# Routed rows scattered two at a time, with a later zero fill and another order of the last half

### Which function is being tuned?

```python
# x: (4, 512, 256) float32
h = layernorm(x) * (1 + ca) + sa
q, k, v = h @ wq, h @ wk, h @ wv             # 32 query heads, 8 key/value heads, width 8
att = softmax(causal(q @ k.T / sqrt(8)))
x = x + ga * ((att @ v) @ wo)
h = layernorm(x) * (1 + cb) + sb             # 2048 rows of 256
scores = softmax(h @ gate_w.T)               # 16 experts in 4 groups; the best 2 groups stay
w, e = top_k(scores in those groups, 4); w = w / w.sum()
routed = sum over the 4 of w * swiglu(h @ up[e].T) @ down[e].T
shared = swiglu(h @ shared_up.T) @ shared_down.T
x = x + gb * (routed + shared)
```

### What does the change do?

GpSimd's zero fill of the padding rows, with the token numbers and the experts' first places, moves from behind half 0 to behind half 1. In the last half, the logits of batch 2 move behind one more group of weighted values, and VectorE's copy of that batch's turned rows moves into the middle of batch 1's choice. The shared expert's pieces stand in another order on TensorE, ScalarE and VectorE. Ahead of every second scatter of routed rows, GpSimd waits until all scatters issued so far have landed.

```diff
--- before.py
+++ after.py
@@ -730,8 +730,6 @@
                                     logits(1)
                                 if (n, g) == (8, 1):
                                     turn_rows2(2)
-                                if (n, g) == (9, 1):
-                                    logits(2)
 
                 def turn_rows2(m):
 
@@ -832,6 +830,7 @@
                 for u in range(HALVES):
                     half(u)
                 weigh_values(HALVES - 1, 8)
+                logits(2)
                 weigh_values(HALVES - 1, 9)
                 positions(1)
 
@@ -889,16 +888,16 @@
                 positions(2)
                 shared_up(0, 2)
                 shared_up(1, 0)
+                shared_up(1, 1)
                 project_last(0)
                 project_last(1)
-                shared_up(1, 1)
                 shared_up(1, 2)
+                shared_up(2, 0)
                 turn_rows2(B - 1)
-                shared_up(2, 0)
+                shared_up(2, 1)
                 logits(B - 1)
                 shared_down(0, 0)
                 shared_down(0, 1)
-                shared_up(2, 1)
                 positions(B - 1)
                 shared_up(2, 2)
                 shared_down(1, 0)
@@ -1136,9 +1135,9 @@
                 shared_silu(1, 2)
                 last_turned()
                 shared_silu(2, 0)
+                shared_silu(2, 1)
                 exponential(B - 1)
                 store(0)
-                shared_silu(2, 1)
                 shared_silu(2, 2)
                 store(1)
                 for k in range(3):
@@ -1303,7 +1302,7 @@
                             inverse_deviation(u // 2 - 1)
                         if u == HALVES - 1 and q == 1:
                             inverse_deviation(B - 2)
-                    if u == 0:
+                    if u == 1:
                         gp.wait_ge(s["counted"], 1)
                         gp.wait_ge(q_out[B - 1], 64 * PARTS)
                         nc.gpsimd.memset(fill[:, :], 0.0).then_inc(s["numbered"], 1)
@@ -1319,6 +1318,8 @@
                     for i in range(QT):
                         for k in range(TOPK):
                             t = m * QT + i
+                            if k % 2 == 0:
+                                above(gp, s["rows_out"], 16 * (TOPK * t + k))
                             gp.indirect_dma_start(x_rows, bass.IndirectOffsetOnAxis(ap=slots[:, t, k:k + 1], axis=0),
                                                   rows[:, t, :], None).then_inc(s["rows_out"], 16)
 
@@ -1490,7 +1491,7 @@
                     nc.vector.tensor_tensor(expd, lg, over(mx, E), ALU.subtract
                                             ).then_inc(s["misc_free"] if m < B - 1 else s["subtracted"], 1)
 
-                def choose(m):
+                def choose(m, between=None):
 
                     dve.wait_ge(s["exp_l"], m + 1)
                     step(nc.vector.tensor_reduce(total, expd, AX.X, ALU.add))
@@ -1504,6 +1505,8 @@
                     step(nc.vector.tensor_tensor(msk.rearrange("p t (g e) -> p t g e", g=G), by_group,
                                                  tmp[:, :, 0:G].unsqueeze(3).to_broadcast([P, QT, G, E // G]),
                                                  ALU.mult))
+                    if between:
+                        between()
 
 
                     for i in range(QT):
@@ -1636,8 +1639,7 @@
                 for i in range(QT):
                     scale_rows(dve, 2, i)
                 invert(u - 1)
-                choose(1)
-                turned_rows(2)
+                choose(1, lambda: turned_rows(2))
                 normalise(u - 1)
                 begin(2)
                 place(1)
@@ -1645,13 +1647,15 @@
                 shared_gated(0, 0)
                 shared_gated(0, 1)
                 place(2)
+                shared_gated(0, 2)
                 dve.wait_ge(y_in[1], 32 * B)
                 for q in range(QT):
                     nc.vector.reciprocal(Yp[1][:, q * P:q * P + P],
                                          Yp[1][:, q * P:q * P + P]).then_inc(s["inverted"], 1)
                 dve.wait_ge(s["inverted"], HALVES - 1 + QT)
                 normalise(u)
-                shared_gated(0, 2)
+                shared_gated(1, 0)
+                shared_gated(1, 1)
                 last_residual(0)
                 last_residual(1)
                 for i in range(QT):
@@ -1659,12 +1663,10 @@
                 norm_mean(dve, B - 1)
                 for i in range(QT):
                     centre(dve, B - 1, i)
-                shared_gated(1, 0)
                 dve.wait_ge(s["spread2"], B)
                 nc.vector.reciprocal(norm_rs[:, (B - 1) * QT:], norm_sd[:, (B - 1) * QT:]).then_inc(s["inverse_sd"], 1)
                 for i in range(QT):
                     scale_rows(dve, B - 1, i)
-                shared_gated(1, 1)
                 shared_gated(1, 2)
                 begin(B - 1)
                 choose(B - 1)
```

### What does the profiler show before the change?

One profiled execution on the slowest core, in us unless ns is written; L12 is line 12 of the kernel. 1 busy time (PEld: TensorE's weight loads), 2 busy tenths in 40 slices (PEclk: granted clock), 3 DMA queues, 4 the chain that ended last, 5 costly groups with the idle time before them and its releaser, 6 DMA issues.

```text
span 680.0 us, 11588 instructions
## 1 busy us (share of the span) xinstructions
PE 606.5 (89%) x3416; PEld 341.7 (50%) x3416; DVE 394.9 (58%) x736; ACT 312.2 (46%) x664; POOL 342.8 (50%) x450
## 2 busy tenths in 40 slices
PE   7978995999999999999989799979999999999920
PEld 5544432334443444344434455657777777677710
DVE  5768574487788888887796567113333333333317
ACT  3534574477576766776762042223333333333300
POOL 5017832435272626362657776416666665665630
PEclk8989698699999999999978799979999999999975
DMA  9787579382414141420124998526666666666667
GB/s 281 197 279 152 177 144 347 74 240 51 97 38 109 38 109 38 109 37 20 27 77 127 361 319 279 192 82 101 111 109 110 110 109 106 107 104 110 93 140 269
DMA packets 83688, 94.85 MB, mean 139 GB/s; under 512 B 12250, under 2 KB 76474, under 8 KB 83374
## 3 DMA queue, kind: packets, MB, share of 16 engines
q1 hardware_dynamic: 67006, 72.72, 38.7%
q0 software_dynamic: 14448, 19.31, 17.3%
q10 hardware_dynamic: 2176, 2.10, 0.9%
HBM read 48.03 MB, written 43.02 MB: 134 GB/s over the span
## 4 chain that ended last, share of the span: by engine, by line
PE 62%; DMA 12%; DVE 10%; ACT 6%; issue 4%; POOL 4%; SPq 2%; POOLq 0%; DVEq 0%; ACTq 0%
PE bank L930 13%; PE bank L948 9%; PE bank L678 9%; PE bank L667 7%; PE bank L645 4%; ACT arena L1085 4%; PE bank L865 3%; DMA y_inverse<-inverse 3%; PE bank L846 3%; DMA y_sum<-arena 3%; PE bank L918 2%; PE bank L648 2%; PE bank L939 2%; DVE negm L1393 2%; POOL arena L1207 2%
## 5 line engine op out<-in xcount | busy, mean ns | idle before, releaser
L1393 DVE TENSOR_REDUCE negm<-bank 128x2 f32<-128x1024 f32 (+3 forms) x176 | 192.5, 1119 | 63.1 <-PE bank L648 62.2
L1085 ACT ACTIVATE arena<-bank 128x512 f32<-128x512 f32 x320 | 181.3, 599 | 99.8 <-PE bank L667 93.7
L1328 POOL DMA_INDIRECT y_sum<-arena x79 | 123.3, 1560 | 96.0 <-DVE arena L1689 86.7
L1207 POOL TENSOR_SCALAR_AFFINE_SELECT arena<-arena 128x512 f32<-128x512 f32 x128 | 80.9, 646 | 121.7 <-ACT arena L1085 119.0
L667 PE MATMUL bank<-arena 75*128 75x512 bf16 x320 | 122.5, 402 | 8.9 <-ACT arena L1085 2.8
L930 PE MATMUL bank<-arena 128*128 x316 | 110.3, 472 | 0.3 <-issue 0.3
L678 PE MATMUL bank<-arena 128*9 128x512 f32 x640 | 89.9, 637 | 9.4 <-issue 7.7
L645 PE MATMUL bank<-arena 72*128 72x128 bf16 (+2 forms) x384 | 84.4, 281 | 4.6 <-DVE negm L1393 4.6
L648 PE MATMUL bank<-arena 118*128 118x128 bf16 x512 | 84.4, 227 | 2.6 <-DMA arena<-k_rows 2.6
L1158 ACT ACTIVATE arena<-bank 128x176 f32<-128x176 f32 x79 | 25.2, 319 | 130.2 <-PE bank L930 130.2
L667 PEld LDWEIGHTS bank<-arena 75*128 75x128 bf16 x320 | 31.0, 100 | 100.9 <-ACT arena L1085 84.3
(11 more groups left out here) (175 smaller groups left out, 617.5 us busy)
## 6 DMA issues: line engine op xcount, KB each, us to landing
arena<-x_rows SPq DMA_DIRECT2D x79, 136.5 KB, 2.5
arena<-q_rows SPq DMA_DIRECT2D x8, 1200.0 KB, 8.9
q_rows<-arena SPq DMA_DIRECT2D x24, 384.0 KB, 4.6
arena<-up_t SPq DMA_DIRECT2D x2, 2816.0 KB, 22.2
arena<-y_sum SPq DMA_DIRECT2D x8, 512.0 KB, 7.0
arena<-down_t SPq DMA_DIRECT2D x2, 1408.0 KB
x_rows<-arena SPq DMA_DIRECT2D x17, 136.5 KB, 3.2
k_rows<-arena SPq DMA_DIRECT2D x24, 96.0 KB, 3.1
```

Source lines behind the costliest of these rows:

```text
L1085: nc.scalar.activation(probs[:, group % SLOTS, g, :], bank[:, score_bank(u, tile), :], ACT.Exp, scale=SCALE).then_inc(s["st_free"], 1)
L1207: nc.gpsimd.affine_select(out=block_, in_=block_, compare_op=ALU.is_ge, fill=0.0, base=0, pattern=[[0, REP], [1, P]], channel_multiplier=- ...
L1328: gp.indirect_dma_start(y_sum[t % 2], bass.IndirectOffsetOnAxis(ap=xt[t % XT][:, D:D + 1].bitcast(U32), axis=0), yo[t % YO], None, compute ...
L1393: nc.vector.tensor_reduce(to, view, AX.X, ALU.max, negate=True).then_inc(s["s_free"], 1)
```

### How fast was the old version?

| what | value |
|---|---|
| time, median of 3 runs | 684.85 us (683.86 to 694.45) |
| the profiled execution: its own time, its span | 681.73 us, 680.0 us |
| TensorE (PE) busy | 606.5 us, 89% of the span |
| VectorE (DVE) busy | 394.9 us, 58% |
| GpSimd (POOL) busy | 342.8 us, 50% |
| ScalarE (ACT) busy | 312.2 us, 46% |
| GpSimd idle ahead of the zero fill (line 1309, at 113.55 us), until the projected queries were stored | 16.14 us |
| the 64 scatters of routed rows (line 1322) | 64.3 us of GpSimd, 1005 ns each |
| the first load of an expert tile (line 548) | at 441.92 us |

### What was predicted before the run?

Scatters bound the expert tiles' start: 341, plus 14 us quiet pairs, 30 us under the weights and 93 us later pairs, gives about 478; tiles 36 us later, 684.85 + 36 about 721. Predicted 720 us, range 705 to 740.

### Faster or slower?

Change in run time: +9.4%.

The changed kernel takes 750.06 us (median of 10 runs, 743.05 to 759.37) against 687.66 us before (10 runs, 679.57 to 694.45). The ratio is 1.0937, with a 95% interval of 1.0874 to 1.1001. The prediction was 720 us, between 705 and 740: the direction was right, the size too small.

A forecast was written before the change was run, and what follows sets the result against it.

The forecast's parts named there:

- the mechanism and the new limit: Routed-row scatters: a pair costs issue, 1.27 us, plus its second landing; scatters, not TensorE, set the expert tiles' start.
- the pairs under the weights' load: Scatters while expert weights load: about 6 to 7 us a pair; summed as 30 us for about 5 pairs.
- some 23 later pairs: Scatter pairs after the weights' load: 4.0 us each, 93 us in all, ending about 478.
- the first pairs: Scatter pairs ahead of the weights' load: 3.5 quiet pairs, 14 us, from 341.
- side sums: Kernel time if all 32 scatter pairs took 4.0 us: 708 us; with 5 us a pair throughout: about 740.
- the dearest case: Scatter pairs at 5 us each throughout: kernel time about 740 us.
- the gain of the later fill: GpSimd's zero fill moved: most of a 7.04 us stall given back, scatters start about 341 instead of 348.
- the new orders: Logits and shared expert's order: perhaps 3 us more saved before 441, but behind the scatters, counting for nothing.
- The other side: Landings shorten to about 1.5 us, 32 pairs end near 430, TensorE sets the start: about 675 us; faster, chance 0.04.

### Why the direction was right and the size wrong

**The main cause.** The wait ahead of every second scatter makes the loss, and nothing else does. With that wait alone added to the kernel before, the kernel took 749.82 us; the whole change takes 750.06; with the wait alone taken out of the change it took 678.34, against 687 to 689 before. At most two scatters may be in flight, so each pair pays one issue step (1.27 us), the landing of its second scatter (2.4 to 8.2 us) and 0.27 us to the next issue. The 32 pairs take 159.4 us up to the last landing, where the 64 issues took 86 before the change (348.0 to 434.3). The loads of the expert tiles need all 64 scatters, so they begin at 506.42 us instead of 441.92, and TensorE idles from about 430 us on.

**Right: the mechanism and the new limit.** The prediction had the scatters, not TensorE, set the start of the expert tiles, by a pair's cost of issue plus landing. The trace shows 31 waits of GpSimd for its own transfers, 86.2 us, and the chain of waits runs through them. With four scatters allowed in flight, and the rest of the change kept, the kernel took 692.76 us: the price of waiting fell from 72 us to 14, against the 678.34 us without any wait. So it is the uncovered landing that costs, not the wait as such.

**Wrong: the pairs under the weights' load were too few and too cheap.** This term of the sum is the step that failed. The prediction gave the pairs under the weights' load 30 us, about 5 pairs of 6 us, the low end of the 6 to 7 us it had worked out for such a pair, and counted some 23 later pairs at 4.0 us. The stretch took 53.3 us for 7 pairs, 7.6 us each (359.13 to 412.41). The 22 pairs after it took 93.1 us, 4.23 us each, and the 3 ahead of it 13.0 us. Against the predicted end of the scatters at 478 us: 5 us from the later start (346 instead of 341), minus 1 from the first pairs, plus 23 from this stretch, and 0 from the rest, where fewer but longer pairs made up the same 93 us. Together 27 us, and the last scatter landed at 505.5. Of the 23 us about half come from the two pairs more and half from the higher price of each.

With the weights loaded only after the scatters, 11 pairs fitted into that stretch, 4.75 us each, and all 32 took 139.6 us instead of 159.4, so the load's traffic is what lengthens most of them. The 5 pairs from 371.28 on, after that load had begun to be issued (367.77), cost 8.2 us each. The 2 ahead of them, 5.7 and 6.5 us, were about as long with the load moved away (6.0 and 5.3); what lengthens those two stays open.

Two smaller slips: the prediction's pair, issue step plus landing, had no term for the 0.27 us from a landing to the next issue, some 8 us over 31 waits, which its rounding up to 4.0 us covered in part. And its side sums are 4 us low: from 341, 32 pairs of 4.0 us give 712 us and not 708, and 5 us a pair give 744 and not 740. The measured mean is 4.98 us a pair, so the dearest case it worked out is nearly what came, and its range ended there.

How long the DMA engines would be busy, and how long landings would be, could be read from the profile of the kernel before: first the stretches (length, busy us by engine, clock, DMA share, GB/s), then the landings of the 16 scatters issued from 389.3 to 408.8 us.

```profile
375.00:396.00 21.00, 16.52 (x40) 8.84 (x39) 13.52 (x29) 4.79 (x7) 16.27 (x16) 0.84 1.04 383
396.00:412.40 16.40, 15.78 (x74) 10.73 (x74) 7.53 (x38) 6.31 (x9) 10.57 (x11) 1.00 0.89 290
412.40:428.00 15.60, 15.60 (x49) 8.88 (x48) 12.12 (x23) 2.99 (x5) 11.20 (x11) 1.00 0.76 259
```

```profile
DMA to landing us min/median/max: 5.0/5.5/6.2
```

The share was still 0.89 up to 412 us and 0.76 up to 428, and the median landing 5.5 us up to 408.8. The prediction's sum let the dear stretch end at 385.

The Trainium skill, "DMA: Bandwidth & Descriptors", section on the anatomy of one DMA, puts a DMA from GpSimd at about 2.0 us fixed, most of it the confirmation of the write, plus bytes over 436 GB/s; for a scatter of 128 rows of 1,092 bytes an estimate from it is 2.3 us. The quiet landings are within 0.2 us of it: 2.4 us at the least and 2.5 at the median from 440 us on. Under the weights' load they are not: landings took up to 8.2 us, so the measured rows decide there.

**Wrong: the gain of the later fill was counted as kept.** The prediction let the scatters start 7 us earlier, since with the zero fill moved behind half 1 GpSimd no longer waits 16.14 us for the projected queries at the end of half 0. The stall went, and with it the 7.74 us that TensorE had stood idle up to 118.73. But VectorE then reached the division of half 0's values before the reciprocals were there. Their store, issued right behind the loads for a later half, took 8.38 us to land, and VectorE waited 5.04 us up to 141.70. At the projection of batch 0, 2.8 us of the gain were left (178.40 instead of 181.20), and the first scatter started 1.9 us earlier (346.12 instead of 348.01). In the profiles of the other kernels run here it started between 343.0 and 347.6 with the later fill and at 348.6 without it, so the gain is 0.4 to 5.6 us, not 7.

**Partly wrong: the new orders were put at 3 us, hidden.** Hidden they are: the wait alone and the whole change take the same time. But they are probably larger. In the trace of the whole change the shared expert's last product ends at 430.10 us, against 441.16 before and 437.94 with the wait alone added: 8 to 11 us earlier, of which 1.9 to 2.5 had been gained by the first scatter. An estimate for the orders from these times is 5 to 9 us. Without the wait, fill and orders together made the kernel 0.04% to 2.2% faster than before (678.34 against 689.22 us). How that divides between fill and orders was not tried.

**The other side did not come.** The prediction left a small chance that landings shorten to about 1.5 us with only two scatters in flight, so that TensorE keeps setting the start; the shortest was 2.4 us. While the weights loaded, the median landing was 5.8 us both with the pair wait (360 to 400 us) and before the change (368 to 390 us): fewer scatters in flight did not shorten it.

The remaining 6 us of the profiled execution lie behind the tiles' start: from the first load to the end it takes 243.7 us, against 238.1 before. TensorE's waits for tile loads after the first one account for it: 6.1 us against 0.6. Why those loads come later stays open. The three other kernels run here whose weights were loaded ahead had 239.1 to 241.3 us.

### What carries over to other kernels?

A wait for one's own transfers is priced by how many may be in flight: what is issued between a transfer and the wait for it must cover its landing. Here, with two in flight, only the scatter's own issue step of 1.27 us stands against a landing of 2.6 us or more. With four in flight three steps, 3.8 us, stand against it: enough in the quiet stretches, too little under the weights' load, where the median landing was 5.8 us. Landing is not one number; size each stretch by the landing and the DMA share of that very stretch, and read where the busy stretch ends before summing. A stall that is removed early in a pipeline may only bare the next transfer that was hidden behind it; here some 2 to 3 us of 7 were left.

### What was not expected?

Landings under the weights' load reached 8.2 us with at most two scatters in flight, against 6.8 us before with issues 1.27 us apart, though the scatters' own traffic was thinner; why stays open. And from 440 to 506 us, with TensorE idle, its granted clock stood at 0.50, the 1.2 GHz level; the first two tiles' products (line 929) then took 5.05 us for 8, where later ones take 1.19 us for 4. The kernel before, where TensorE had been idle for only 3.46 us ahead of its tiles and the granted clock was 0.63 just after (444.6 to 448.0), took 5.06 us for the same 8, so the long idle cost nothing more there.
